# The sign of an FP4 block quantizer moved from VectorE to a Sign activation on ScalarE

### What does this kernel compute?

```python
_GRID = [0.0, 0.5, 1.0, 1.5, 2.0, 3.0, 4.0, 6.0]
_MID  = [0.25, 0.75, 1.25, 1.75, 2.5, 3.5, 5.0]

def fp4_quant_dequant(x):                  # blocks of 16 along the last dim
    xb = x.reshape(shape[:-1] + (shape[-1] // 16, 16))
    scale = jnp.maximum(jnp.max(jnp.abs(xb), -1, keepdims=True) / 6.0, 1e-12)
    xn = xb / scale
    idx = jnp.searchsorted(_MID, jnp.abs(xn))
    return (_GRID[idx] * jnp.sign(xn) * scale).reshape(shape)

def ffn(x):                                # 1024 -> 2816 -> 1024
    h = silu(fp4_linear(x, w_gate)) * fp4_linear(x, w_up)
    return fp4_linear(h, w_down)

x = x + attention(layernorm(x))            # 16 heads of 64, causal, rope
x = x + ffn(layernorm(x))
```

### Which lines change?

The sign was made in two VectorE steps: x >= 0 as 0 or 1 in bf16 (L163), then times 2 minus 1 (L186). Both go. ScalarE writes `s2` with one Sign activation, which waits for the input, and for the VectorE step that makes the scales, and comes after |x| in ScalarE's queue. The last VectorE step now waits for it. An input of zero now has sign 0 instead of +1.

```diff
         def c1(v):
             v.tensor_scalar(bmc[:, 0:nb], bm[:, 0:nb], 6e-12, None,
                             Alu.max)
-            v.tensor_scalar(sh[:, 0:nb], bm[:, 0:nb], 6e-12, 1.0 / 12.0,
-                            Alu.max, Alu.mult)
-            return v.tensor_scalar(sg[:, 0:F], src.ap()[:, soff:soff + F],
-                                   0.0, None, Alu.is_ge)
+            return v.tensor_scalar(sh[:, 0:nb], bm[:, 0:nb], 6e-12,
+                                   1.0 / 12.0, Alu.max, Alu.mult)
         v1a = sch.add("vector", c1, waits=[(sDVE, v1r)], inc=sDVE)
+        as2 = sch.add("scalar", (lambda c: c.activation(
+            s2[:, 0:F], src.ap()[:, soff:soff + F], AFT.Sign)),
+            waits=list(waits1) + [(sDVE, v1a)], inc=sACT)
...
             v.tensor_scalar(qa[:, 0:F], u, TH[0], None, Alu.is_gt)
-            v.tensor_scalar(qc_[:, 0:F], u, TH[4], None, Alu.is_gt)
-            return v.tensor_scalar(s2[:, 0:F], sg[:, 0:F], 2.0, -1.0,
-                                   Alu.mult, Alu.add)
+            return v.tensor_scalar(qc_[:, 0:F], u, TH[4], None, Alu.is_gt)
...
-        return sch.add("vector", c3g, waits=[(sDVE, vf)], inc=sDVE)
+        return sch.add("vector", c3g, waits=[(sDVE, vf), (sACT, as2)],
+                       inc=sDVE)
```

### What does the profiler show before the change?

The page is one execution under the profiler, slowest core; times in us unless marked ns, Lnnn a source line. Parts: engine busy times, 40 slices in busy tenths (PEclk is TensorE's granted clock), DMA queues, the critical chain, the costliest instruction groups (busy, mean ns, idle before and its releaser), DMA issues.

```text
span 4240.1 us, 28891 instructions; the slowest of 8 cores (4204.5 to 4240.1 us)
## 1 busy us (share of the span) xinstructions
PE 1852.8 (44%) x6864; PEld 685.8 (16%) x6864; DVE 2618.3 (62%) x4870; ACT 1042.7 (25%) x1488; POOL 54.0 (1%) x104
## 2 busy tenths in 40 slices
PE   1544444435434354344546434444444444444444
PEld 0211111111111021111112221111111111111111
DVE  2275674765757747566554107777777777777776
ACT  4332332323313233132331331111111111111111
POOL 0000000000000000000000000000000000000000
PEclk9856556556565565655657556666666666666666
DMA  2001011110110101101014330000000000000000
GB/s 85 30 30 45 23 36 31 30 45 16 37 37 30 45 14 33 38 26 44 14 30 156 111 98 5 10 11 10 10 10 10 10 11 10 10 10 10 10 10 5
DMA packets 49093, 131.45 MB, mean 31 GB/s; under 512 B 8610, under 2 KB 16930, under 8 KB 48803
## 3 DMA queue, kind: packets, MB, share of 16 engines
q1 hardware_dynamic: 39012, 95.51, 7.8%
q0 software_dynamic: 9920, 34.09, 2.0%
HBM read 95.50 MB, written 34.08 MB: 31 GB/s over the span
## 4 chain that ended last, share of the span: by engine, by line
DVE 55%; PE 18%; issue 9%; DMA 9%; ACT 7%; DVEq 1%; SPq 0%; ACTq 0%; POOLq 0%
PE psAB L484 2%; PE psCD L484 2%; DVE qcAF L218 2%; DVE quF L175 2%; DVE quE L175 2%; DVE qcA L218 2%; DVE qcAF L202 2%; DVE qcBF L193 2%; DVE qcBF L211 2%; DVE qcA L202 2%; DVE qcB L193 2%; DVE qcB L211 2%; DVE qbmF L151 2%; DVE qtE L213 2%; DVE qtE L195 2%
## 5 line engine op out<-in xcount | busy, mean ns | idle before, releaser
L651 PE MATMUL psO<-PT,vaug 128*65 128x512 bf16 x512 | 268.9, 628 | 317.0 <-DVE PT L642 272.8
L1063 PE MATMUL psO<-wdqT,hqT_t 128*128 128x512 bf16 x704 | 301.7, 603 | 102.9 <-ACT hqT_t L1051 101.7
L175 DVE TENSOR_TENSOR quE<-qxs,qr 128x1024 f32<-128x1024 f32 (+1 forms) x68 | 81.2, 1194 | 226.6 <-ACT qxs L154 219.5
L1017 PE MATMUL psT<-idn_b,xqb 128*128 128x128 bf16 x128 | 16.2, 307 | 454.6 <-DVE xqb L241 454.6
L1041 PE MATMUL psT<-idn_b,hqb 128*128 128x128 bf16 x352 | 44.0, 259 | 383.3 <-DVE hqb L241 373.7
L629 ACT ACTIVATE PT<-psAB,nb 128x1024 bf16<-128x1024 f32 x160 | 178.2, 1114 | 133.0 <-PE psAB L608 133.0
L642 DVE TENSOR_TENSOR PT<-PT,mskb 128x512 bf16<-128x512 bf16 x128 | 48.5, 420 | 244.2 <-ACT PT L629 244.2
L484 PE MATMUL psAB<-wqkvp,xlT 128*128 128x384 bf16 x512 | 107.0, 358 | 208.6 <-DVE wqkvp L473 208.6
L151 DVE TENSOR_REDUCE qbmF<-xl2c 128x32 f32<-128x512 f32 x32 | 21.8, 683 | 250.9 <-ACT xl2c L1002 250.9
L750 PE MATMUL psT<-idn_b,attokn 128*64 128x128 bf16 x256 | 33.0, 309 | 321.4 <-DVE attokn L741 301.5
L608 PE MATMUL psAB<-QTr,KTr 64*128 64x512 bf16 x320 | 164.7, 617 | 10.7 <-ACT KTr L574 10.7
(11 more groups left out here) (161 smaller groups left out, 4421.7 us busy)
## 6 DMA issues: line engine op xcount, KB each, us to landing
wstg<-wqkv SPq DMA_DIRECT2D x8, 1536.0 KB, 9.1
wfE<-wg SPq DMA_DIRECT2D x22, 512.0 KB, 3.9
wfE<-wu SPq DMA_DIRECT2D x22, 512.0 KB, 3.8
x_a<-x SPq DMA_DIRECT2D x16, 512.0 KB, 3.3
wfE<-wd SPq DMA_DIRECT2D x16, 512.0 KB, 4.1
x_c<-x SPq DMA_DIRECT2D x16, 512.0 KB, 3.7
xscr<-x1b POOLq DMA_DIRECT2D x16, 512.0 KB, 3.0
x_t<-xscr SPq DMA_DIRECT2D x16, 512.0 KB, 3.8
```

The costliest lines, as they stand in the source:

```text
L175: return v.tensor_tensor(qu.ap()[:, 0:F].rearrange("p (b k) -> p b k", k=16), xsq.ap()[:, 0:F].rearrange("p (b k) -> p b k", k=16), rbb, A ...
L651: return te.matmul(av_banks[abk], vaug.ap()[:, kcp, hh, :], PT[:, kcp % 4, :], start=(kcp == 0), stop=(kcp == nkc - 1), skip_group_check=True)
L1063: ins = te.matmul(psO[:, nh * 512:(nh + 1) * 512], hqT_t.ap()[:, j, :], wdqT.ap()[:, j, nh * 512:(nh + 1) * 512], start=(j == 0), stop=(j ...
```

### What were the times without the change?

| | |
|---|---|
| median of 3 runs | 4230.84 us (4229.61 to 4231.88) |
| profiled execution: time, span of its slowest core | 4241.62 us, 4240.1 us |
| granted TensorE clock, mean, core 7 | 0.616 |
| busy in the span: VectorE, TensorE, ScalarE | 2618.3 (62%), 1852.8 (44%), 1042.7 us (25%) |
| chain that ended last: VectorE, TensorE, ScalarE | 55%, 18%, 7% |
| 130 to 2250 us (attention, weights): VectorE, TensorE, ScalarE | 1290.14, 950.52, 608.10 us busy, clock 0.56 |
| 2500 to 4240 us (feed-forward): VectorE, TensorE, ScalarE | 1242.12, 751.04, 293.27 us busy, clock 0.66 |
| \|x\| on ScalarE: 128x1024 (and 768), 128x512 of hidden columns | 1036 ns x68, 596 ns x96 |
| loads of ScalarE's function table in the whole span | 6, of 1283 ns each |

### What was expected?

VectorE's quantization chain was taken to bound the kernel where the change acts. Attention's 37 us and feed-forward's 45 us (64 less 16 x 1.2) sum to 82 us won, giving 4150 us, range 4110 to 4205.

### What happened to the run time?

The kernel now needs 1.7% less time.

The changed kernel takes 4154.95 us (median of 8 runs, 4152.12 to 4174.51) against 4230.22 us (8 runs of the kernel before beside it). The ratio is 0.9826, with a 95% interval of 0.9811 to 0.9841. The profiled execution spans 4151.2 us.

What follows compares the result with a forecast made beforehand.

Steps and rivals of the forecast that it cites:

- What a chain wins: Quantization chains: two removed VectorE steps, less overlap, win 0.9 us per weight piece, 0.53 us per 512-column chunk.
- What feed-forward gives back: Feed-forward: Sign delays transposes' copy 1.2 us, costing 16 x 1.2 us of 64, leaving 45 us.
- What attention wins: Attention weight pieces: 68 x 0.55 = 37 us; 0.35 us where |x| wait hides first step, 0.9 us elsewhere.
- The way to the other side: Every Sign brings two 1.28 us table loads on ScalarE, delaying copy and exponentials: about 4350 us; one chance in twelve.

### Why was the prediction right?

The forecast was 4150 us with a range of 4110 to 4205; measured were 4154.95 us. The main cause of the 75 us gained is that two VectorE steps left each of 196 quantization chains in stages that VectorE paces: with the change in feed-forward alone the kernel took 4185.0 us against 4227.09, and in the full change the attention stage, which holds the other chains, went from 2097.0 to 2063.8 us.

- **What a chain wins.** The forecast took 0.53 us for a 512-column chunk, the two steps less their overlap. With the Sign left out altogether the chunks' period fell from 11.57 to 11.04 us (medians), which is 0.53 us. With the Sign it fell to 11.11 us at best: the last VectorE step now waits for ScalarE too, and starts 0.07 us later for it, although the Sign is long done (idle time before 80 of these steps 8.7 us before, 14.5 us after). The forecast had no term for this second wait, and that is its mis-sized term: 45 us were forecast for feed-forward and 38 came (1594.8 to 1559.2 us in 15 of 16 tiles), and leaving the Sign out gave 7 us more than putting it where it delays nothing (1531.5 against 1538.4 us).
- **What feed-forward gives back.** The forecast said that the Sign would start when the scales are there, move ScalarE's copy of the transposes, for which TensorE waits, by 1.2 us, use up a slack of 1.4 us, and leave two or three of a tile's six chunks with little, 19 us in all. The copy moved by 1.17 us, the slack was 1.1 to 1.4 us in the mean of chunks 2 to 4 and VectorE's own gain took 0.46 us of it, and chunks 1 to 3 kept 0.07 us of about 1.4 together. That this was the cause was shown by putting the Sign behind the copy: with the same work on ScalarE the 15 tiles went from 1559.2 to 1538.4 us and the kernel to 4136 us. A Sign ahead of the copy that does not wait for the scales (copy 0.52 us late instead of 1.17) gave 1538.7 us and 4135 us; three quarters of what the chunks had lost came back there, and the rest of the gain came from the ends of the tiles, for a reason that stays open.
- **What attention wins.** The forecast was 37 us, with the first step partly hidden behind VectorE's wait for |x| and a little given back by the Sign; measured were 31 to 33 us. Two steps of 0.9 us together in 68 weight pieces would be 61 us. The wait for |x| grew by 22 us (215.1 to 237.5, in the 60 pieces of 1024 columns), as it must where the step taken away was hidden behind it. Leaving the Sign out gave 11 us more (2052.6 us), 5 to 7 of them in the longest blocks of queries; that the Sign delays exponentials there, for which TensorE waits, is likely, but was not told apart from the second wait. These figures overshoot the sum by some 5 us, so its parts are not resolved better than that. That the hidden step would count if the wait for |x| were taken away was read from the trace, not tried.
- **The way to the other side.** The forecast gave one chance in twelve to a reload of the function table at each Sign. None came: the trace after has the same 6 loads of 1283 ns as before, and 196 Signs among Exp, Silu and |x|. The page "ScalarE: Activation LUTs" of the Trainium skill (section on table sets) says that cheap functions are in every set, without naming Sign; here Sign behaves as one of them.

The sum was nearer than its parts, which was in part luck: feed-forward and attention came to about 70 us where 82 were forecast, and 75 were measured. The other 5 us were not placed in a stage.

A change of clock is not needed for any of this. The stage that was not changed kept its time (attention 2094.4 us with the change in feed-forward alone, 2097.0 us before). On core 0 the mean granted clock, as a share of full speed, was 0.56 in attention before, 0.55 after and 0.56 without the Sign, and in feed-forward 0.67, 0.69 and 0.67: the kernel without the Sign was the fastest of all at the clock of the kernel before.

### What carries over to other kernels?

When a step is moved from a paced engine to an idle one, its duration there matters less than its place in that engine's queue. Here a Sign of 0.63 us that stood waiting for 0.53 us held up all that stood behind it on ScalarE. So look for the next instruction in the queue that another engine needs, compare its new lateness with the slack at the end of that loop, and put the moved step behind it: in this feed-forward stage that was worth 20 us. In attention, taking the Sign's wait away changed nothing (2062.5 against 2063.8 us), so look at the queue of each stage by itself. Price also the new wait in the consumer, even when the producer is long done, and count as hidden whatever the paced engine did while it was waiting for something else anyway.

### What did the runs show of the hardware?

A VectorE step that waits for another engine's semaphore beside VectorE's own started about 0.07 us later than with its own alone, although the other engine had long finished (idle time before 80 such steps 8.7 us with one wait, 14.5 us with two, 8.3 us with one again). A step that had both waits in all kernels, the product of |x| and the scales, shows the same idle time of about 0.18 us each in the kernel before (20.1 us before 112 steps).

Sign on ScalarE takes the time of |x| (631 against 632 ns at 128x512) and, among Exp, Silu, copies and |x|, brought no load of a function table (6 loads before and after).
